# Second mixture of experts: the router's logits issued ahead of the first second layers, and the router's steps run in one piece on VectorE

## What was changed

TensorE's list: the logits of the next group stand in round 1 between `hidden` and `outputs`, where they stood behind `outputs`. VectorE's list: all of `top_two` runs in round 1, behind the scaling of that round, where six steps ran in round 1 and the rest in round 2; in round 2 `weights` comes first, then `join`, then the scaling, where the order was scaling, `join`, rest of `top_two`, `weights`. The instructions are the same ones, and ScalarE's, GpSimd's and the DMA queue's lists are as they were.

```diff
@@ mix2_pe, step
                     for u in (2 * v, 2 * v + 1):
                         hidden(g, u)
+                    if v == 1 and ahead is not None:
+                        logits(pe, "x", ahead, 1 - par)
                     for u in (2 * v - 2, 2 * v - 1):
                         if u >= 0:
                             outputs(g, par, u)
...
-                    if v == 1 and ahead is not None:
-                        logits(pe, "x", ahead, 1 - par)
@@ mix2_v, step
                 for k in range(U // 2):
+                    if k == 2 and wgt is not None:
+                        next(wgt)
+                        next(wgt)
+                    if k == 2 and late(g, 1):
+                        join(g - 1, 1)
                     if k + 2 < 8:
                         scale(g, par, k + 2)
                     elif ahead is not None:
                         scale(ahead, 1 - par, k - 6)
-                    if k == 2 and late(g, 1):
-                        join(g - 1, 1)
                     if k == 5:
                         join(g, 0)
-                    if top is not None:
-                        for _ in range((0, 6, 9)[k] if k < 3 else 0):
-                            next(top, None)
-                    if k == 2 and wgt is not None:
-                        next(wgt)
-                        next(wgt)
+                    if k == 1 and top is not None:
+                        for _ in top:
+                            pass
```

## The program it belongs to

```python
def _L1_ffn_ref(x, Wg, bg, bias, W1, b1, W2, b2):
    x_flat = x.reshape(-1, D_MODEL)                    # 64 features
    gate_logits = x_flat @ Wg + bg + bias              # 8 experts
    topk_vals, topk_idx = jax.lax.top_k(gate_logits, TOP_K)   # 2
    topk_w = jax.nn.softmax(topk_vals, axis=-1)
    combine = (jax.nn.one_hot(topk_idx, NUM_EXPERTS, dtype=x.dtype) * topk_w[..., None]).sum(axis=1)
    h = jax.nn.relu(jnp.einsum('td,edh->teh', x_flat, W1) + b1)
    y = jnp.einsum('teh,ehd->ted', h, W2) + b2
    out = jnp.einsum('ted,te->td', y, combine)
    return out.reshape(x.shape)
...
h = h + _L1_ffn_ref(_layernorm(h, axis=-1), ...)
```

## Where the time went without the edit

| | |
|---|---|
| time, median of 3 runs | 1115.61 us (1109.55 to 1115.82) |
| profiled execution | 1114.08 us, span 1112.3 us |
| granted TensorE clock, mean of the span | 0.964; 1.00 in each 27 us window from 835 to 1079 us |
| busy, share of the span | TensorE 87%, VectorE 65%, ScalarE 40%, GpSimd 23% |
| from 890 to 917 us (27 us) | TensorE busy 25.60, VectorE 17.60, ScalarE 16.07 us |
| first layers, L615 | 132.9 us busy, idle before them 9.4 us |
| second layers, L626 | 129.2 us busy, idle before them 0.0 us |
| one scaling, L1088 | 1144 ns mean; 0.96 us in a lone instance at 899.93 us |
| one join, L1093 | 0.55 us at 900.81 us |

### One profiled run, no edit

How to read it: one execution, slowest core, us unless ns; L and a number is a source line. 1 busy time by engine, 2 the same in 40 slices (tenths; PEclk the granted TensorE clock), 3 DMA queues, 4 the chain that set the end, 5 groups by cost and what they waited for, 6 DMA issues and landing times. The chain is left out here.

```text
span 1112.3 us, 18194 instructions
## 1 busy us (share of the span) xinstructions
PE 969.1 (87%) x7254; PEld 571.7 (51%) x7254; DVE 724.5 (65%) x1368; ACT 440.6 (40%) x645; POOL 252.4 (23%) x172
## 2 busy tenths in 40 slices
PE   3859966899999979999998799999589999999996
PEld 0313355577767645454443577777444444444442
DVE  2958787744445466767677488888656666666652
ACT  1010145233333344454543222323155656666653
POOL 1000054063443440000001144444322111211100
PEclk8889989899999989999999899999889999999999
DMA  6959030000000000000000000000156555585653
GB/s 142 220 106 213 2 90 1 3 2 1 1 1 1 1 29 1 1 1 1 1 1 1 15 29 16 29 29 15 27 127 140 124 125 119 127 182 115 134 126 89
DMA packets 39938, 66.32 MB, mean 60 GB/s; under 512 B 28304, under 2 KB 30448, under 8 KB 37936
## 3 DMA queue, kind: packets, MB, share of 16 engines
q1 hardware_dynamic: 39414, 64.59, 25.9%
q10 hardware_dynamic: 378, 0.52, 0.2%
q0 software_dynamic: 64, 0.07, 0.0%
HBM read 59.77 MB, written 5.36 MB: 59 GB/s over the span
## 5 line engine op out<-in xcount | busy, mean ns | idle before, releaser
L427 POOL TENSOR_TENSOR ln_rs<-ln_ve,nhalf 128x12 f32<-128x12 f32 x44 | 100.6, 2286 | 320.9 <-DVE ln_ve L384 218.9
L1367 ACT ACTIVATE hc<-ps 128x768 f32<-128x768 f32 x176 | 133.0, 807 | 78.6 <-PE ps L615 78.3
L615 PE MATMUL ps<-zc,gw1x 64*64 64x384 f32 x1408 | 132.9, 493 | 9.4 <-DVE zc L1088 9.4
L626 PE MATMUL ps<-hc,gw 64*64 64x384 f32 x1408 | 129.2, 482 | 0.0
L1088 DVE SCALAR_TENSOR_TENSOR zc<-ztm,cS 128x768 f32<-128x768 f32 x88 | 99.3, 1144 | 44.2 <-DMA cS<-router_weights 41.0
L1037 DVE TENSOR_TENSOR hc<-hact,ps 128x768 f32<-128x768 f32 x88 | 83.8, 953 | 57.0 <-PE ps L551 36.6
L890 DVE TENSOR_TENSOR zs<-sig,ps 128x768 f32<-128x768 f32 x44 | 41.9, 954 | 84.7 <-PE ps L325 67.9
L1333 ACT ACTIVATE hact<-ps,fb 128x768 f32<-128x768 f32 x88 | 74.5, 897 | 56.8 <-PE ps L541 56.8
L626 PEld LDWEIGHTS ps<-hc,gw 64*64 64x64 f32 x1408 | 53.9, 133 | 59.6 <-issue 54.9
L615 PEld LDWEIGHTS ps<-zc,gw1x 64*64 64x64 f32 x1408 | 50.0, 133 | 61.1 <-issue 58.5
L452 POOL TENSOR_TENSOR lnbuf<-hid,ln_mean 128x768 f32<-128x768 f32 x21 | 31.6, 1504 | 201.1 <-DVE ln_mean L440 200.9
(11 more groups left out here) (240 smaller groups left out, 1724.8 us busy)
## 6 DMA issues: line engine op xcount, KB each, us to landing
cS<-router_weights SPq DMA_DIRECT2D x88, 384.0 KB, 8.7
rowsA<-in_x_rows_dram SPq DMA_DIRECT2D x16, 528.0 KB, 14.8
rowsB<-in_x_rows_dram SPq DMA_DIRECT2D x8, 528.0 KB, 12.8
tabc<-in_tables_dram SPq DMA_DIRECT2D x11, 384.0 KB, 2.9
out_dram<-hid SPq DMA_DIRECT2D x8, 384.0 KB, 10.9
xch<-in_x_dram SPq DMA_DIRECT2D x4, 512.0 KB, 8.7
lnbuf<-in_x_dram SPq DMA_DIRECT2D x2, 1024.0 KB, 28.2
out_dram<-hid SPq DMA_DIRECT2D x4, 256.0 KB, 3.7
```

Of the source, the lines that this page charges most:

```text
L427: p.tensor_tensor(ln_rs[:, par], ln_ve[:, par], nhalf[:, :], ALU.pow).then_inc(S(ph + "rs_ready"), 1)
L615: mm = pe.matmul(ps[half[f], 2 * (u % 2) + h, 0:TW], gw1x[half[h], P * e + 64 * f:P * e + 64 * f + 64], zc[half[h], k, :], start=True, sto ...
L626: mm = pe.matmul(ps[half[h], ZX + r, 0:TW], gw2[half[r], e, :], hc[half[r], u % 4, h, :], start=(e == 0), stop=(e == 7), skip_group_check= ...
L1367: s.activation(hc[:, u % 4], ps[:, b:b + 2, 0:TW], ACT.Relu).then_inc(S("xh_act"), 1)
```

## Measured

Change in run time: -1.3%.

| | before | after |
|---|---|---|
| time, median | 1114.94 us (1109.55 to 1115.82) | 1098.78 us (1097.73 to 1100.53) |
| ratio, 95% interval | | 0.9865 (0.9835 to 0.9895) |
| span of the profiled execution | 1112.3 us | 1095.9 us |
| one step, from one turn of the tokens (L478) to the next | 26.83 us (892.80 to 919.63) | 25.21 us (887.76 to 912.97) |
| second mixture, from the start of the first L615 to that of the last L505 | 293.59 us (809.72 to 1103.31) | 278.70 us (808.26 to 1086.96) |

The change takes 16.2 us off the median. The page after shows the same busy times within a microsecond and a half, on a shorter span: nothing was made cheaper.

A forecast was written before the change was run, and what follows sets the result against it. The prediction took TensorE to bound the second mixture; ten waits of 1.4 us for the router's shares, less about 1 us given back, made 13 us, so 1102.5 us, 8 times in 10 between 1097 and 1108 us.

The forecast's parts named there:

- the sum: Second mixture: ten removed waits of 1.4 us at the shares' turn, less about 1 us, gain 13 us.
- The fear: Round 5: VectorE some 0.6 us later against TensorE for sum and join, perhaps giving back a tenth or two a step.
- The way to the other side: Shares no sooner, join and scaling end near 906.4; first layers wait 0.7 us in each of ten steps, 1122 us.
- by a few tenths: Put-off join and fifth scaling done by about 904.0, before the first layers need it at 904.36 us.

## Looking back

### Why the prediction was right

The forecast was 1102.5 us, a gain of 13 us; the measured time is 1098.78 us against 1114.94, a gain of 16.2 us.

**The cause.** In each of ten steps of the second mixture TensorE stood still in round 3, ahead of the turn of the router's shares (`turn_comb`, three transposes at L498), until VectorE had finished the shares for the next group: 13.7 us in ten recorded waits. The change brings the shares forward by more than that wait: in the changed kernel they lie ready 1.12 us before the turn starts (the forecast had over 1 us), no wait for them is recorded, and the step falls from 26.83 to 25.21 us. That VectorE's way to the shares sets TensorE's step was shown from both sides. With the place of the logits on TensorE moved and nothing else, the router began 1.29 us earlier against the first layers of round 1 (the forecast had 1.4), the step fell by 1.28 us, and the kernel took 1100.38 us where the old one took 1115.22. With six added steps of 0.29 us on VectorE ahead of the gap, the changed kernel's step rose to 26.88 us and its time from 1098.97 to 1114.74 us. This delay did not restore the old wait alone: 0.70 us a step came back at the turn, 0.68 at the first layers that wait for the scaling behind it, 0.35 at the turn of the sum in round 5.

**Which half.** The forecast took two causes together: the router's logits, twelve matmuls that TensorE issues one block earlier, and the router's run on VectorE without scaling and join in it. The logits alone, with VectorE's list as it was, gave 1100.38 us, a gain of 14.8 us. VectorE's new order alone gave 1108.92 us, a gain of 6.3 us: it brought the shares forward by nearly as much (the turn started 1.34 us sooner behind the bias matmul), but scaling and join were now behind them and late in their turn. Together they gave 16.2 us, less than the sum of the two, since both take away the same wait. So the move on TensorE carries the gain; VectorE's order adds 0.34 us a step on top of it (25.55 us with the logits alone, 25.21 with both).

**The step that was mis-sized** is the sum, ten waits of 1.4 us less about 1 us given back, which made 13 us. The recorded wait is too small a measure of what its end gives: the turn now starts 0.28 us after the start of the bias matmul ahead of it (L518), not 1.84, so 1.56 us were won, and with the turn itself overlapping the next one by 0.06 us more, 1.62 us a step. The recorded wait begins at the end that the profile gives to the matmul ahead, while the next one may start before that end. The Trainium skill says so of that end, under Perfetto Trace Analysis, section Tensor Engine Instruction (MATMUL, LD_WEIGHTS): the profiler estimates a matmul's end rather than observing it. This trace fits that: blocks of matmuls recorded as 1.47 us long start 1.29 us apart. The first of the ten steps gained less, 0.2 us in one profile and 0.9 in another; nine times 1.62 us and this make 14.8 to 15.5 us. And nothing was given back: VectorE's join of round 5 came 0.33 us later against TensorE (0.64 us behind the start of the second layers, 0.31 before), where the forecast had 0.6, and TensorE's turn of that sum (L505) follows the second layers by 1.40 us from start to start, in the kernel before and after alike. The fear had ground, though: with VectorE's order alone that distance was 1.75 us.

**The way to the other side** was told as shares that come no sooner, with the scaling behind them late by 0.7 us for the first layers of round 4. Its mechanism is real, and in the changed kernel its condition was not met: with VectorE's order alone the first layers of round 4 waited for the scaling in ten of ten steps and started 0.62 us later behind the turn. In the changed kernel this scaling is early by 0.37 us: of the 1.75 us of the six added steps, 0.70 and 0.68 us showed up to there. The forecast's "by a few tenths" was right.

**What the steps do not account for.** The profiled spans differ by 16.4 us, the second mixture by 14.9 us; the other 1.5 us lie ahead of its first matmul, in code that is the same in both. That matmul starts between 807.4 and 810.8 us in the six profiles of this case, and in the two of the changed kernel 2.5 us apart, so such shifts come from run to run. From the first L615 to the last L505, one profile each, the mixture took 293.6 us before, 278.7 and 278.0 in the changed kernel, 281.5 with the logits alone and 289.2 with VectorE's order alone. So counted the change gives 14.9 or 15.6 us and the logits alone 12.1; VectorE's order gives 4.4 us alone and about 3 us on top of the logits, where the medians of the whole kernel differ by 1.4 us at overlapping ranges. The interval of the ratio, 0.9835 to 0.9895, holds a gain of 15 as well as of 16 us.

### What to carry to other kernels

Where the bounding engine waits once a step for a chain on another engine, look first at what that chain itself waits for: here the cheaper of two cures was to issue the chain's input one block earlier on the bounding engine. It cost nothing that a trace showed: from the first layers of round 1 to the bias matmul of round 3 TensorE took 9.51 us before (893.60 to 903.11) and after (888.56 to 898.07). Clearing the chain of other work was worth less here and had its own price, for what is pushed behind the chain also has a deadline; write down the time at which each displaced piece is wanted before moving it. Size the gain of a removed wait by the distance between starts with and without it, not by the recorded idle time.

### What the runs showed of the hardware that was not expected

The first matmuls of the second mixture run at the lower clock, and for how long differs from run to run. TensorE had stood idle for 9.4 us in the kernel before and for 9.1 and 9.2 us in the two profiles of the changed one, and all three start at a granted clock of 0.50 (1.2 GHz; PEclk is the figure behind GpSimd's). In the kernel before, whose first matmul starts at 809.72 us, the clock was 0.83 on the mean from 812.5 to 815 us:

```profile
810.00:812.50 2.50, 2.50 (x17) 0.58 (x12) 0.93 (x2) 0.81 (x1) 0.00 (x0) 0.50 1.03 224
812.50:815.00 2.50, 2.50 (x26) 1.67 (x26) 1.34 (x2) 2.00 (x3) 0.00 (x0) 0.83 1.05 236
```

In the changed kernel, whose first matmul starts at 808.26 us, it was only 0.68 in the same stretch, which lies 1.5 us later behind that matmul:

```profile
810.00:812.50 2.50, 2.50 (x14) 1.14 (x6) 1.83 (x2) 1.50 (x2) 0.00 (x0) 0.50 1.00 216
812.50:815.00 2.50, 2.50 (x20) 1.10 (x19) 0.00 (x0) 1.68 (x3) 0.00 (x0) 0.68 1.02 221
```

In its second profile the first matmul starts at 810.75 us, and the granted clock was 0.98 from 815 to 817.5 us, as far behind it as the stretch with 0.68. The second block of first layers, which falls in these stretches, took 2.27 us in the one profile and 1.54 in the other:

```profile
812.50 2.27 PE L615 MATMUL ps<-zc,gw1x 64*64 64x384 f32 x16
```

and in the second profile:

```profile
814.99 1.54 PE L615 MATMUL ps<-zc,gw1x 64*64 64x384 f32 x16
```

The first step of the changed kernel, from the first turn of tokens to the next, was 26.31 us long in one profile and 25.57 in the other, against 26.48 before: a gain of 0.2 or 0.9 us in the first step for the same program.
